# A two-layer graph network: r1, products, head and tail in another order, and the output formed whole on VectorE

### Which function is being tuned?

```python
def _L0_gnn_ref(X, A, W, a, bias_a, bias_W):
    XW = jnp.einsum('bnf,fo->bno', X, W)
    s_j = jnp.einsum('bnf,f->bn', XW, a[0, :f])
    s_i = jnp.einsum('bnf,f->bn', XW, a[0, f:])
    den = jnp.exp(s_i[:, :, None] + s_j[:, None, :] + bias_a[None, None, :])
    num = jnp.einsum('bik,bkj->bij', A, den)
    nz = num != 0
    att = jnp.where(nz, den / jnp.where(nz, num, 1.0), 0.0)
    buf = jnp.einsum('bij,bjf->bif', att, XW)
    return jnp.einsum('bij,bjf->bif', A, buf) + bias_W

def _L1_gnn_ref(clip, adj_mat, W, bias, prelu_a):
    clip_fc = jnp.einsum('bnf,of->bno', clip, W)
    graph_o = jnp.einsum('bnm,bmo->bno', adj_mat, clip_fc) + bias
    return jnp.where(graph_o >= 0, graph_o, prelu_a[0] * graph_o)

h = jnp.maximum(_layernorm(x), 0.0)
x = x + _L0_gnn_ref(h, adj, ...)
h = jnp.maximum(_layernorm(x), 0.0)
x = x + _L1_gnn_ref(h, adj, ...)
```

### What was edited?

- The adding transfer is gone. All batches use `scale_negative` and `add_positive` (two VectorE operations a half in place of one), and ScalarE's queue stores the finished output of batches 0 to 4, the load queue that of batches 5 to 7.
- `product_whole` does the high parts of the first four blocks for both halves, then the low parts, then the rest. Its first part waits for the high part alone.
- ScalarE does `relu_centred` of the next batch ahead of `keep_turned`.
- Head: one block of the product instead of four ahead of `spread_projection(1)`; `row_exponentials(1)` ahead of `normalise(0, 0)`; the batches 0 to 3 have projections, weighted sums, finishing and the parts of e in other places; VectorE forms the parts of e of batch 3.
- Tail: both copies of product 6 come ahead of the second half of batch 7's `normalise`; batch 7's output is projected, finished and stored in three parts (a half and two quarters), the last in another PSUM tile (R).

```diff
@@ -39,7 +39,7 @@
...
-    added = range(B - 2)
+    last_parts = (slice(0, HT), slice(HT, HT + HT // 2), slice(HT + HT // 2, T))
...
@@ -207,14 +204,14 @@
...
-            for b in range(len(added), B - 1):
+            for b in range(B - 3, B - 1):
                 sp.wait_ge(out_ready, 2 * b + 2)
                 sp.dma_start(out_d[b], out_sb[b % RING][:].rearrange("p t f -> p (t f)")).then_inc(out_stored[b % RING], 16)
-            for h in range(2):
-                s = (B - 1) % RING
-                sp.wait_ge(out_ready, 2 * (B - 1) + h + 1)
-                sp.dma_start(out_d[B - 1, :, HT * F * h:HT * F * (h + 1)],
-                             out_sb[s][:, half(h), :].rearrange("p t f -> p (t f)")).then_inc(out_stored[s], 16)
+            s = (B - 1) % RING
+            for i, t in enumerate(last_parts):
+                sp.wait_ge(out_ready, 2 * (B - 1) + i + 1)
+                sp.dma_start(out_d[B - 1, :, F * t.start:F * t.stop],
+                             out_sb[s][:, t, :].rearrange("p t f -> p (t f)")).then_inc(out_stored[s], 16)
...
@@ -268,7 +265,7 @@
...
                 tt(e[:, :, 1], e[:, :, 0], e_hi[:, :, 0], ALU.subtract).then_inc(e_step, 1)
-                pool.wait_ge(e_step, b + 1)
+                pool.wait_ge(e_step, b + (1 if b < 3 else 0))
                 tt(e[:, :, 2], e[:, :, 1], e_hi[:, :, 1], ALU.subtract).then_inc(e_ready, 1)
...
@@ -281,12 +278,6 @@
...
                 tt(lo_sb[s][:, half(h), :], h2_sb[:, half(h), :], hi_sb[s][:, half(h), :], ALU.subtract).then_inc(lo_pool, 1)
-
-            def add_to_stored(b):
-                s = b % RING
-                pool.wait_ge(x1_stored[b % X1_RING], 16 * (b // X1_RING) + 16)
-                pool.wait_ge(out_ready, 2 * b + 2)
-                pool.dma_start(out_d[b], out_sb[s][:].rearrange("p t f -> p (t f)"), accum_op=ALU.add).then_inc(out_added[s], 16)
...
@@ -319,32 +310,28 @@
...
                 variance1(b + 2)
-            for t in range(2, B):
-                if t > 2:
-                    at(variance1, t + 1)
-                    pool.wait_ge(g_ready, t + 1)
-                if t == 3:
-                    lower_part(t - 1, 0)
+            at(add_bias, 3, 0)
+            at(add_bias, 3, 1)
+            variance2(2)
+            for t in range(3, B):
+                at(variance1, t + 1)
+                pool.wait_ge(g_ready, t + 1)
                 at(add_bias, t + 1, 0)
-                if t > 3:
-                    lower_part(t - 1, 0)
+                lower_part(t - 1, 0)
                 at(add_bias, t + 1, 1)
-                if t > 2:
-                    lower_part(t - 1, 1)
+                lower_part(t - 1, 1)
                 at(e_parts, t + 1)
-                if t > 2:
-                    add_to_stored(t - 3)
                 if t in whole:
...
                     root2(t, 1)
-            add_to_stored(B - 3)
...
             y = Y[:].rearrange("p h (u f) -> p (h u) f", f=F)
+            r_last = R[:, 0:F * HT // 2].rearrange("p (u f) -> p u f", f=F)
...
@@ -387,6 +374,13 @@
...
                 tt(s_sb[:, 1, :], sj_sb[:], ba_sb[:], ALU.add).then_inc(sj_ready, 1)
+
+            def e_parts(b):
+                e, e_hi = e3_sb[b % RING], e3_hi[b % RING]
+                dve.wait_ge(ei_ready, b + 1)
+                tt(e[:, :, 1], e[:, :, 0], e_hi[:, :, 0], ALU.subtract).then_inc(ev_step, 1)
+                dve.wait_ge(ev_step, 1)
+                tt(e[:, :, 2], e[:, :, 1], e_hi[:, :, 1], ALU.subtract).then_inc(e_ready, 1)
...
@@ -419,22 +413,10 @@
...
                 dve.wait_ge(xb_ready, 2 * b + h + 1)
-                if h == 0:
-                    since(dve, x1_stored[b % X1_RING], 16 * (b // X1_RING) if b - X1_RING in added else 0)
                 for u in range(HT * h, HT * (h + 1)):
...
                 ins.then_inc(x1_ready, 1)
-
-            def leak(b, h):
-                s = b % RING
-                dve.wait_ge(neg_ready, 2 * b + h + 1)
-                if b == 0 and h == 0:
-                    dve.wait_ge(nal_ready, 2)
-                if h == 0:
-                    since(dve, out_added[s], 16 * (b // RING))
-                stt(out_sb[s][:, half(h), :], neg_sb[:, half(h), :], lack_sb[:], y[:, half(h), :],
-                    ALU.mult, ALU.add).then_inc(out_ready, 1)
...
@@ -464,17 +446,23 @@
...
-            def scale_negative(b, h):
-                dve.wait_ge(neg_ready, 2 * b + h + 1)
-                stt(px_sb[:, half(h), :], neg_sb[:, half(h), :], nal_sb[:], x1_sb[b % X1_RING][:, half(h), :],
+            def scale_negative(b, i, t):
+                dve.wait_ge(neg_ready, 2 * b + i + 1)
+                if b == 0 and i == 0:
+                    dve.wait_ge(nal_ready, 1)
+                stt(px_sb[:, t, :], neg_sb[:, t, :], nal_sb[:], x1_sb[b % X1_RING][:, t, :],
                     ALU.mult, ALU.add).then_inc(px_ready, 1)
-            def add_positive(b, h):
+            def add_positive(b, i, t, positive):
                 s = b % RING
-                dve.wait_ge(px_ready, 2 * (b - len(added)) + h + 1)
-                if h == 0:
-                    since(dve, out_added[s], 16 * (b // RING))
-                stt(out_sb[s][:, half(h), :], y[:, half(h), :], 0.0, px_sb[:, half(h), :], ALU.max, ALU.add).then_inc(out_ready, 1)
+                dve.wait_ge(px_ready, 2 * b + i + 1)
+                if i == 0:
+                    since(dve, out_stored[s], 16 * (b // RING))
+                stt(out_sb[s][:, t, :], positive, 0.0, px_sb[:, t, :], ALU.max, ALU.add).then_inc(out_ready, 1)
+
+            def finish(b, h):
+                scale_negative(b, h, half(h))
+                add_positive(b, h, half(h), y[:, half(h), :])
...
@@ -522,35 +510,31 @@
...
             stats1(3)
+            finish(0, 0)
             lower_half(1, 1)
+            finish(0, 1)
...
             stats1(4)
+            e_parts(3)
             dots(3, 1)
...
             column_weights(3)
-            g_parts(3)
-            leak(0, 0)
-            leak(0, 1)
             for t in range(3, B - 1):
-                if t > 3:
-                    g_parts(t)
-                    dots(t + 1, 0)
-                    row_exponents(t + 1)
-                    attend(t)
-                else:
-                    attend(t)
-                    dots(t + 1, 0)
-                    row_exponents(t + 1)
+                g_parts(t)
+                dots(t + 1, 0)
+                row_exponents(t + 1)
+                attend(t)
                 dots(t + 1, 1)
                 column_exponents(t + 1)
-                leak(t - 2, 0)
+                scale_negative(t - 2, 0, half(0))
                 column_weights(t + 1)
                 at(stats1, t + 2)
-                leak(t - 2, 1)
+                add_positive(t - 2, 0, half(0), y[:, half(0), :])
+                finish(t - 2, 1)
...
@@ -560,19 +544,21 @@
...
             moments2(t, 1)
-            leak(t - 2, 0)
+            finish(t - 2, 0)
             lower_half(t, 0)
-            leak(t - 2, 1)
+            finish(t - 2, 1)
             lower_half(t, 1)
-            for b in (t - 1, t):
-                for h in range(2):
-                    scale_negative(b, h)
-                    add_positive(b, h)
+            finish(t - 1, 0)
+            finish(t - 1, 1)
+            for i, part in enumerate(last_parts):
+                scale_negative(t, i, part)
+                add_positive(t, i, part, y[:, part, :] if i < 2 else r_last)
...
             y = Y[:].rearrange("p h (u f) -> p (h u) f", f=F)
+            r_last = R[:, 0:F * HT // 2].rearrange("p (u f) -> p u f", f=F)
...
@@ -624,8 +609,14 @@
...
                 act.wait_ge(y_done, 2 * b + h + 1)
-                since(act, out_ready, 2 * (b - 1) + h + 1)
+                since(act, px_ready, 2 * (b - 1) + h + 1)
                 run(neg_sb[:, half(h), :], y[:, half(h), :], ACT.Relu, scale=-1.0).then_inc(neg_ready, 1)
+
+            def negative_last(i, t):
+                b = B - 1
+                act.wait_ge(y_done, 2 * b + i + 1)
+                since(act, px_ready, 2 * (b - 1) + (2 if i else 1))
+                run(neg_sb[:, t, :], y[:, t, :] if i < 2 else r_last, ACT.Relu, scale=-1.0).then_inc(neg_ready, 1)
...
@@ -637,9 +628,9 @@
...
-            def store_x1(b):
-                act.wait_ge(x1_ready, 2 * b + 2)
-                act.dma_start(out_d[b], x1_sb[b % X1_RING][:].rearrange("p t f -> p (t f)")).then_inc(x1_stored[b % X1_RING], 16)
+            def store(b):
+                act.wait_ge(out_ready, 2 * b + 2)
+                act.dma_start(out_d[b], out_sb[b % RING][:].rearrange("p t f -> p (t f)")).then_inc(out_stored[b % RING], 16)
...
@@ -655,8 +646,8 @@
...
             set_up_bias()
+            row_exponentials(1)
             normalise(0, 0)
-            row_exponentials(1)
             upper_part(0, 0)
...
@@ -668,30 +659,27 @@
...
             copy_product(0, 1)
+            negative(0, 0)
             upper_part(1, 0)
...
             copy_sum(2)
+            negative(0, 1)
```

(102 more changed lines are left out.)

### Where does the old version spend its time?

The page is one execution under the profiler, slowest core; times in us unless marked ns, Lnnn a source line. Parts: engine busy times, 40 slices in busy tenths (PEclk is TensorE's granted clock), DMA queues, the critical chain, the costliest instruction groups (busy, mean ns, idle before and its releaser), DMA issues.

```text
span 164.5 us, 4432 instructions
## 1 busy us (share of the span) xinstructions
PE 126.9 (77%) x1576; PEld 82.1 (50%) x1588; DVE 112.5 (68%) x622; ACT 80.4 (49%) x215; POOL 88.7 (54%) x164
## 2 busy tenths in 40 slices
PE   0023830999778997899995999499968999998970
PEld 0022630564577446974692349333963479434650
DVE  1474589994999998599379924995289404971633
ACT  1620188326345712972389036931595139293440
POOL 0366363375326948977856884488448802822000
PEclk9999999999955699569999699959996999999996
DMA  5989999999997679983999989969998700256133
GB/s 158 411 315 379 406 418 418 426 414 394 343 420 317 243 289 370 424 334 36 288 359 426 331 215 364 414 275 151 374 397 350 126 7 4 18 112 96 32 127 127
DMA packets 8869, 45.70 MB, mean 278 GB/s; under 512 B 1392, under 2 KB 1776, under 8 KB 4752
## 3 DMA queue, kind: packets, MB, share of 16 engines
q1 hardware_dynamic: 6336, 38.87, 59.9%
q0 software_dynamic: 928, 3.28, 12.3%
q10 hardware_dynamic: 1584, 3.28, 5.2%
HBM read 38.08 MB, written 7.34 MB: 276 GB/s over the span
## 4 chain that ended last, share of the span: by engine, by line
PE 46%; DVE 20%; issue 10%; POOL 8%; DMA 8%; ACT 6%; ACTq 0%; DVEq 0%; POOLq 0%
PE GT L785 27%; DVE prod_sb L374 6%; PE R L745 5%; PE Q L755 4%; DMA w0t_sb<-w0t 4%; DMA w1t_sb<-w1t 4%; PE Y L795 4%; ACT h_sb L611 4%; POOL lo_sb L283 4%; DVE x_sb L425 3%; DVE st_sb L442 3%; PE S L764 2%; POOL xb_sb L277 2%; POOL rs_sb L263 1%; PE S L774 1%
## 5 line engine op out<-in xcount | busy, mean ns | idle before, releaser
L785 PE MATMUL GT<-adj_sb,hi_sb 128*128 128x512 bf16 x128 | 54.3, 425 | 6.9 <-POOL lo_sb L283 6.2
L785 PE MATMUL GT<-adj_sb,lo_sb 128*128 128x512 bf16 x128 | 54.0, 422 | 0.0
L374 DVE SCALAR_TENSOR_TENSOR prod_sb<-r_sb,WA 128x128 f32<-128x128 f32 x128 | 28.0, 282 | 4.6 <-PE WA L733 2.7
L611 ACT ACTIVATE h_sb<-x_sb,nb_sb,rs_sb 128x128 f32<-128x128 f32 x64 | 26.2, 480 | 6.1 <-POOL nb_sb L265 6.1
L785 PEld LDWEIGHTS GT<-adj_sb,hi_sb 128*128 128x128 f16 x128 | 13.4, 105 | 26.3 <-issue 12.0
L277 POOL TENSOR_TENSOR xb_sb<-x_sb,bw_sb 128x512 f32<-128x512 f32 x16 | 20.8, 1310 | 9.8 <-DVE g_sb L412 9.3
L745 PE MATMUL R<-e_sb,adj_sb 128*128 128x3 bf16 x512 | 14.7, 165 | 13.7 <-POOL e_sb L272 7.9
L785 PEld LDWEIGHTS GT<-adj_sb,lo_sb 128*128 128x128 f16 x128 | 13.2, 103 | 17.9 <-issue 5.1
L745 PEld LDWEIGHTS R<-e_sb,adj_sb 128*128 128x128 bf16 x512 | 14.0, 99 | 15.4 <-POOL e_sb L272 8.1
L623 ACT ACTIVATE gt_sb<-GT 128x512 f32<-128x512 f32 x16 | 9.5, 594 | 24.5 <-PE GT L785 24.5
L582 ACT ACTIVATE r_sb<-x_sb,nm_sb 128x128 f32<-128x128 f32 x64 | 19.5, 388 | 3.5 <-DVE nm_sb L368 3.4
(11 more groups left out here) (79 smaller groups left out, 153.4 us busy)
## 6 DMA issues: line engine op xcount, KB each, us to landing
adj_sb<-adj SPq DMA_DIRECT2D x32, 1024.0 KB, 11.4
x_sb<-x SPq DMA_DIRECT2D x8, 512.0 KB, 13.4
out<-x_sb ACTq DMA_DIRECT2D x6, 512.0 KB, 7.5
out<-out_sb POOLq DMA_DIRECT2D x6, 512.0 KB, 5.5
out<-out_sb SPq DMA_DIRECT2D x1, 512.0 KB, 2.6
out<-out_sb SPq DMA_DIRECT2D x2, 256.0 KB, 2.0
w0t_sb<-w0t ACTq DMA_DIRECT2D x1, 64.0 KB, 6.7
bw_sb<-bias_w ACTq DMA_DIRECT2D x1, 64.0 KB, 10.0
```

Source lines behind the costliest of these rows:

```text
L374: ins = stt(prod_sb[:, u, :], r1_sb[b % X_RING][:, u, :], ROOT / 2.0, WA[:, i, :], ALU.mult, ALU.mult, accum_out=dots_sb[:, i, u:u + 1])
L611: ins = run(h2_sb[:, u, :], x1_sb[b % X1_RING][:, u, :], ACT.Relu, scale=rs2_sb[s][:, u:u + 1], bias=nb2_sb[s][:, u:u + 1])
L785: ins = mm(GT[:, h, :], part[b % RING][:, c, :], adj_hi[b % ADJ_RING][:, HT * h:HT * (h + 1), c, :], start=(c == 0 and part is hi_sb), sto ...
```

### How long did it take before?

| | before |
|---|---|
| time, median of 2 runs | 167.67 us (167.47 to 167.87) |
| time of the profiled execution | 166.34 us |
| its span | 164.5 us |
| PE, DVE, ACT, POOL busy | 77%, 68%, 49%, 54% |
| mean granted TensorE clock | 0.909 |
| DMA traffic, mean over the span | 45.70 MB, 278 GB/s |
| six stores of x1 on ScalarE's queue | 512 KB each, 7.5 us to landing |
| six adding transfers on GpSimd's queue | 512 KB each, 5.5 us to landing |
| ScalarE waits for the turned sum (L638 after L770) | 10.9 us in 8 waits |

### Did it help?

The edit saved 5.1% of the run time.

The changed kernel takes 157.32 us (median of 11 runs, 156.01 to 158.43), the kernel before 166.01 us (median of 10 runs, 164.46 to 167.87). The ratio is 0.949, with a 95% interval of 0.945 to 0.954: 5.1% faster. Medians take all runs of a kernel, ratios and intervals only its fast ones, within 1.5% of its fastest.

The account below looks back on a forecast made before the run. The prediction took TensorE to set the pace from batch 2 on, at 17.6 us a batch. Its terms, 6 + 1 + 1.3 + 1.5 + 1 - 1 = 9.8 us, off 167.7 us gave 158 us, range 153 to 163.5 us.

Parts of the forecast that it names:

- the waits: Loop, ahead of the product in three batches: high part first and earlier r1 cover TensorE's 2.1 us gaps, 6 us gained.
- the tail: End of the kernel: it loses GpSimd's transfer issue and gets a smaller last store, about 1 us gained.
- the clock: Inside the loop's product: slow clock (8.99 us against 7.51 us) becomes rarer, 1 us counted over three batches.
- VectorE's cost: Output halves: one VectorE operation becomes two, 8.3 us in all, mostly fitting its idle time; 1 us taken off.
- the head: Before the loop: one product block instead of four ahead of the projection shortens the second attention step's wait, 1.3 us gained.
- batch 3: Around batch 3: the projections fill waits of TensorE, 1.5 us gained.
- a way to a slower kernel: Loop: VectorE's 8.3 us delays the next weights, lower clock fills the gaps, about 173.7 us; chance of slower 0.03.

### Why was the prediction right, and which of its terms were not?

The forecast was 158 us, the time is 157.3 us. The direction, the main mechanism and the size of the sum held. Of its six terms the waits held and the tail came to two thirds; the clock was too small, VectorE's cost did not come, and the head and batch 3 together came to nothing.

**The main cause.** In the loop TensorE stood 2.05 us a batch ahead of the big second-layer product, waiting for its input, and then ran into a stretch at the lower clock (granted 0.50, about 3.4 us) inside that product, so that it took 8.99 us where it takes 7.22 us at full clock. The change fills that wait, by starting with the high part and by forming r1 in ScalarE's own wait. With those two orders alone, put into the kernel before, it took 157.87 us against 166.25 us, as large a gain as that of the whole change. With both orders put back as before and all the rest of the change kept, it took 169.95 us, a ratio of 1.014 (1.004 to 1.025) on the lower two of its four times: no gain at all.

**The waits, forecast 6 us.** The prediction had both orders together cover the gaps of 2.1 us ahead of the product. Right: three times 2.05 us are gone from the trace.

**The clock, forecast 1 us.** The prediction saw that the product ran slow and counted 1 us over three batches for it. Right in kind, under-sized. It took the 7.51 us of product 2 (the product of batch 2) as the good case, and the first 0.5 us of that product was itself at the lower clock; at full clock it takes 7.22 us. When unused matmuls filled the same waits in the kernel before, the time fell from 165.19 to 161.27 us, 3.9 us, though the products still started only when their low part was there. In its trace that is 1.6 us in each of three batches, 4.8 us in all. In the changed kernel's trace two batches ran wholly at full clock and the third lost 2.5 us to a fall of the clock with no wait just ahead of it, so 1.9 us was left (8.08 us for the three batches less 6.15 us of waits).

**VectorE, a forecast cost of 1 us.** The second operation for each half of the output was to make VectorE nearly the limit. It cost nothing in the loop. Its busy time rose from 112.5 to 120.1 us, while its waits for the row sums fell from 18.5 to 7.4 us. With the added work a batch took 14.1 us, and without it, in the kernel with the two orders alone, 14.1 us as well. TensorE, busy 13.9 us of each, sets the pace.

**The head, 1.3 us.** One block of the product instead of four ahead of a projection was to let the attention step of batch 1 start sooner. It did, and the gain went no further. The attention step of batch 1 waits 0.65 us in place of 2.02 us, and the column sums of batch 2 start at 48.06 us, 1.45 us earlier. By the end of product 2 all of it is given back.

**Batch 3, 1.5 us.** This is the step that failed. The prediction counted waits of TensorE around batch 3 that projections would fill and did not ask what ScalarE waits for there. The change puts the turned sum of batch 3 behind the weighted sums of batch 3; ScalarE's normalise of batch 2 stands behind the copy of that turned sum and starts at 69.18 us, not at 65.91 us. (1.77 us of these 3.27 us are that order. What the rest comes from was not tested; r1 of batch 4 and VectorE's output of batch 0 now come first.) So TensorE gets a new wait of 1.81 us ahead of product 2, and 3.4 us at the lower clock fall into that product: 8.96 us against 7.51 us before. With the turned sum of batch 3 and its spreading moved ahead of its weighted sums and nothing else, the changed kernel took 153.74 us, ratio 0.932 in place of 0.949. The changed kernel with the order of r1 and that of the product put back has a wait of 3.05 us at the same place; it ends product 2 at 84.06 us against 80.15 us in the kernel before, more than the whole of its loss.

**The tail, 1 us.** 0.66 us in the trace, from the end of product 5 to the end of the span (30.81 against 31.47 us). In the kernel before with only the two new orders in its loop it was again 31.5 us (155.3 - 123.76), so this belongs to the tail's own changes.

**The adding transfer.** That it went had no part in the loop's gain: the kernel that kept it ran its batches in 14.1 us. Without the two orders the changed kernel, which has no such transfer, was no faster than the kernel before, though its loss around batch 3 is in that too. Whether the 3.2 MB less would pay once TensorE is no longer the limit was not tried.

The sum, 9.8 us, stands against 8.3 us between the two spans: 6 became 6.15 us (waits), 1 became 1.93 (clock), a cost of 1 became none (VectorE), 1 became 0.66 (tail), and 2.8 became -0.44 (head and batch 3). So part of the closeness is errors that cancelled, and part is the base: the forecast of 158 us was 9.8 us from a median of 167.67 us over two runs, and over ten runs the kernel before has 166.01 us. The prediction also named a way to a slower kernel, about 173.7 us: VectorE's added 8.3 us would delay the next weights, and a lower clock would fill the gaps. VectorE's work delayed nothing in the loop. The lower clock did take back 2.5 us of one batch.

### What carries over to other kernels?

A wait of TensorE ahead of its densest work is priced twice: by its length, and by the stretch at the lower clock that can fall into that work afterwards. Look at the granted clock in windows around each wait before sizing a change that removes it. Two changes that shorten the same wait do not add up; once it is short, the second is worth only the remainder. And when operations are reordered on one engine, follow what the engine that feeds the next dense stretch waits for: one matrix-vector product in the wrong place cost about 2% here.

### What did the runs show of the hardware?

- In the kernel before, the clock fell 0.3 to 1.4 us after a wait of 2.05 us was over, for about 3.4 us. That is not always so: with both orders put back in the changed kernel it fell 0.1 us after the end of one such wait, and 0.5 and 0.8 us before the end of the two others. In both kernels the falls came 17.1 us apart and the waits 17.4 to 17.6 us apart, so the fall moves against the wait. After waits of 0.83 us (the changed kernel with r1 put back behind the copy of the turned sum) it did not fall in those products, and eight unused 128x512 matmuls in the place of the wait kept it at full.
- It also fell once in the changed kernel with no wait just ahead, at 112.6 us, for 6.8 us, after two batches at full clock. What the engine did there was the same small matmuls as in the batches before. The changed kernel with the turned sum of batch 3 moved has such a fall too, at 98.6 us, for 3.4 us, with no wait but one of 0.29 us that ended 2.9 us earlier. So the waits are one cause of falls and not the only one; the cause of these two stays open.
- Where a low stretch falls decides its price. In the kernel before, 64 matmuls of 128x3 took 1.87 us at the low clock (50.66 us) and 1.76 us at the full one (83.84 us); eight fp32 matmuls of the projection took 1.92 and 1.05 us, and the big product's 128x512 matmuls began every 0.43 and every 0.225 us. The same low stretch is nearly free in the 128x3 matmuls of the sums and costs nearly half its length in the product.
